# Down's rank inputs on column halves, one weight piece outside the ring, and mask tiles placed between token tiles

**Trace summary.** How to read it: one execution, slowest core, us unless ns; L and a number is a source line. 1 busy time by engine, 2 the same in 40 slices (tenths; PEclk the granted TensorE clock), 3 DMA queues, 4 the chain that set the end, 5 groups by cost and what they waited for, 6 DMA issues and landing times.

```text
span 3916.2 us, 42260 instructions; the slowest of 8 cores (3870.5 to 3916.2 us)
## 1 busy us (share of the span) xinstructions
PE 3843.2 (98%) x17770; PEld 1699.9 (43%) x17770; DVE 1009.9 (26%) x1184; ACT 671.9 (17%) x643; POOL 306.5 (8%) x574
## 2 busy tenths in 40 slices
PE   7999999999999999999999999999999999999999
PEld 3444444444444444444444444444444444444444
DVE  2522345333222421122211122211212112122114
ACT  1335553455410321000000000000000000000001
POOL 1000000000000000000000000001000010000000
PEclk8889999999999999999999999999999999999999
DMA  7464445545565544446344645347353455634444
GB/s 111 65 109 74 75 72 78 81 76 79 108 137 81 114 73 80 78 74 123 69 76 81 127 76 112 72 76 140 64 122 66 82 107 98 123 67 76 78 84 125
DMA packets 94416, 353.16 MB, mean 90 GB/s; under 512 B 10510, under 2 KB 14862, under 8 KB 88342
## 3 DMA queue, kind: packets, MB, share of 16 engines
q0 software_dynamic: 84064, 293.38, 45.2%
q1 hardware_dynamic: 10166, 57.07, 4.6%
HBM read 631.02 MB, written 12.73 MB: 164 GB/s over the span
## 4 chain that ended last, share of the span: by engine, by line
PE 94%; DVE 2%; ACT 2%; issue 1%; DMA 1%; DVEq 0%; POOL 0%; ACTq 0%; POOLq 0%
PE PS L620 67%; PE PS L855 18%; PE PS L683 3%; PE PS L640 2%; PE PS L896 1%; PE PS L810 1%; PE PS L839 1%; ACT GU L1020 1%; DVE ACC L1101 1%; PE PS L823 1%; DMA HOMEL<-wstream 1%; PE PS L709 0%; DVE XB L1230 0%; ACT L1003 0%; DVE GU L1191 0%
## 5 line engine op out<-in xcount | busy, mean ns | idle before, releaser
L620 PE MATMUL PS<-XA,RINGF 128*128 128x512 bf16 x4224 | 921.9, 379 | 6.4 <-ACT GU L1020 6.4
L620 PE MATMUL PS<-U,RINGA 128*128 128x512 bf16 x3200 | 711.4, 387 | 0.0
L620 PE MATMUL PS<-XB,RINGF 128*128 128x512 bf16 x2944 | 642.8, 379 | 6.5 <-ACT GU L1020 6.5
L620 PEld LDWEIGHTS PS<-XA,RINGF 128*128 128x128 bf16 x4224 | 408.9, 98 | 510.3 <-issue 24.9
L620 PEld LDWEIGHTS PS<-U,RINGA 128*128 128x128 bf16 x3200 | 317.9, 99 | 393.3 <-issue 67.5
L620 PEld LDWEIGHTS PS<-XB,RINGF 128*128 128x128 bf16 x2944 | 284.6, 98 | 362.6 <-issue 24.9
L855 PE MATMUL PS<-RINGF,GU 128*128 128x512 bf16 x1672 | 365.9, 380 | 16.4 <-DVE XB L1230 9.3
L620 PE MATMUL PS<-XA,RINGA 128*128 128x512 bf16 x1664 | 377.6, 392 | 0.0
L511 POOL DMA_DIRECT2D RINGF<-wstream x352 | 188.0, 537 | 2363.4 <-PE PS L896 1191.6
L1101 DVE TENSOR_TENSOR ACC<-ACC,PS 128x1024 f32<-128x1024 f32 (+1 forms) x104 | 118.2, 1136 | 709.4 <-PE PS L823 494.5
L1020 ACT ACTIVATE GU<-PS 128x1024 bf16<-128x1024 f32 x44 | 45.1, 1025 | 1386.7 <-PE PS L896 1386.7
(11 more groups left out here) (146 smaller groups left out, 1999.8 us busy)
## 6 DMA issues: line engine op xcount, KB each, us to landing
RINGF<-wstream POOLq DMA_DIRECT2D x304, 512.0 KB, 6.4
RINGA<-wstream POOLq DMA_DIRECT2D x96, 640.0 KB, 7.1
RINGA<-wstream POOLq DMA_DIRECT2D x52, 512.0 KB, 6.2
XB<-x1t SPq DMA_DIRECT2D x16, 1024.0 KB, 15.1
RINGF<-wstream POOLq DMA_DIRECT2D x40, 384.0 KB, 4.6
XA<-x1t SPq DMA_DIRECT2D x12, 1024.0 KB, 15.2
ACC<-xn SPq DMA_DIRECT2D x8, 1024.0 KB, 31.2
out<-ACC SPq DMA_DIRECT2D x8, 1024.0 KB, 3.8
```

The source lines that it names most:

```text
L620: mm = e.matmul(PS[s][:, n0:n0 + HALF], buf[:, o + k * 128:o + k * 128 + 128], rhs(k)[:, n0:n0 + HALF], start=(k == 0), stop=(k == kb - 1 ...
```

**Starting point.**

| | us |
|---|---|
| time, median of 3 (3881.5 to 3882.38) | 3881.72 |
| the profiled execution's own time | 3917.71 |
| its span (slowest core, core 2) | 3916.2 |
| fastest core of that execution (core 6) | 3870.5 |
| TensorE busy in the span | 3843.2 (98%) |
| VectorE busy | 1009.9 (26%) |
| ScalarE busy | 671.9 (17%) |

**Reference program.**

```python
x = layernorm(x + attn(x))     # left * RG-LRU(conv(x Wr)), then Wo; 2048 -> 2560 -> 2048
# ffn on x; 8 experts f, rank inputs of 64 = 8 (k) x 8 (r)
def _fused_linear(x, W, qa, qb, scale, w):
    out = x @ W.T
    a = jnp.einsum('th,krh->tkr', x, qa)
    b = jnp.einsum('tkr,khr->tkh', a, qb)
    mix = jnp.einsum('tkh,tk->th', b, w)
    return out + scale[None, :] * mix
def expert(...):
    xe = x + w @ muW.T                                  # the mask-up
    gate = silu(_fused_linear(xe, gW, gqa, gqb, gs, w)) # 2048 -> 1408
    up = _fused_linear(xe, uW, uqa, uqb, us, w)
    return _fused_linear(gate * up, dW, dqa, dqb, ds, w) # 1408 -> 2048
y = jnp.einsum('fth,tf->th', outs, scalar)
sh = silu(x @ sh_gate_W.T) * (x @ sh_up_W.T) @ sh_down_W.T
x = layernorm(x + y + sh)
```

**Modification.** Three things. The rank inputs of an expert pair are computed with stationary tiles of 64 columns, one written to PSUM partitions 0 to 63 and one to 64 to 127, in turns. The piece `("wo", 3, 3)` gets a place of its own and is loaded ahead of the pieces of column chunk 1. The mask tiles of chunk c+1 are issued in Down between the token tiles at the end of chunk c (three) and the start of chunk c+1 (one); VectorE's additions follow the same order. In the first chunk three mask tiles stand ahead, and VectorE scales QBD after the first four additions.

```diff
             def dqa(ins, f=f, h=h):
-                a = np.zeros((KB_I, 128, 128), np.float32)
-                a[:, :, h * 64:h * 64 + 64] = gf(ins, "L0_ffn_down_qa", f).reshape(64, II).T.reshape(
-                    KB_I, 128, 64)
-                return a.transpose(1, 0, 2).reshape(128, KB_I * 128)
-            P.append((("dqa", p, h), 128, KB_I * 128, dqa))
+                a = gf(ins, "L0_ffn_down_qa", f).reshape(64, II).T.reshape(KB_I, 128, 64)
+                return a.transpose(1, 0, 2).reshape(128, KB_I * 64)
+            P.append((("dqa", p, h), 128, KB_I * 64, dqa))
...
+        HOME_W = at("HOMEW", 2560, BF16, O_XB + 24576)
...
+                elif key == ("wo", NC_ - 1, 3):
+                    where[key] = (HOME_W, 0, None)
+                    landed[key] = (homew_in, 16)
...
             for c in range(NC_):
-                for i in range(4):
-                    load(("wo", c, i), ("wo", c, i) if i < 3 else
-                         ("wo", c, 3) if c < NC_ - 1 else ("wo3", NT - 1))
+                if c == 1:
+
+                    e.wait_ge(lr_ready, KB_H)
+                    load(("wo", NC_ - 1, 3))
+                for i in range(4 if c < NC_ - 1 else 3):
+                    load(("wo", c, i), ("wo", c, i) if i < 3 else ("wo", c, 3))
...
                     for h in (0, 1):
                         wait_piece(e, ("dqa", p, h))
-                        buf, o, _ = where["dqa", p, h]
-                        for k in range(KB_I):
-                            e.wait_ge(gu_ready, gu_nth(2 * p + h, k))
-                            for n0 in (0, HALF):
-                                mm = e.matmul(PS[s][:, n0:n0 + HALF], buf[:, o + k * 128:o + k * 128 + 128],
+                    for k in range(KB_I):
+                        e.wait_ge(gu_ready, gu_nth(2 * p + 1, k))
+                        for n0 in (0, HALF):
+
+                            for h in (0, 1):
+                                buf, o, _ = where["dqa", p, h]
+                                mm = e.matmul(PS[s][h * 64:h * 64 + 64, n0:n0 + HALF],
+                                              buf[:, o + k * 64:o + k * 64 + 64],
                                               gu_(2 * p + h, k)[:, n0:n0 + HALF],
-                                              start=(h == 0 and k == 0), stop=(h == 1 and k == KB_I - 1))
+                                              start=(k == 0), stop=(k == KB_I - 1))
                     mm.then_inc(ready[s], 1)
...
                 for c in range(NC_):
-                    if nxt is not None:
-                        for i in range(4):
-                            mask(nxt, 4 * c + i)
+                    if nxt is not None and c == 0:
+                        for i in range(3):
+                            mask(nxt, i)
...
+                            if i == 0 and t == 1 and nxt is not None:
+                                mask(nxt, 4 * c + 3)
+                            if i == 5 and p != "s":
+                                if t == NT - 1:
+                                    mm.then_inc(eaten, 1)
+                                if c == 0 and t == 0:
+                                    e.wait_ge(aw_ready, 3 * p + 3)
+                                    e.wait_ge(qbd_ready, p + 1)
+                                mm = low(s, n0, t, c)
+                            if i == 5 and t % 2 == 1:
                                 mm.then_inc(ready[s], 1)
+
+                                if nxt is not None and c < NC_ - 1 and t > 1:
+                                    mask(nxt, 4 * (c + 1) + (t - 3) // 2)
...
+                if nxt is not None:
+                    for i in range(4):
+                        xe_(nxt, i)
+                if p != "s":
                     e.wait_ge(qbd_in, 16 * (p + 1))
                     e.wait_ge(scd_in, 32 * (p + 1))
                     e.tensor_mul(QBD[:], QBD[:], SC[:]).then_inc(qbd_ready, 1)
                 for c in range(NC_):
-                    if nxt is not None:
-                        for i in range(4):
-                            xe_(nxt, 4 * c + i)
-                        if c == 2:
-                            scale_qb(nxt)
+                    if nxt is not None and c == 2:
+                        scale_qb(nxt)
...
+                        if nxt is not None and c < NC_ - 1 and j:
+                            xe_(nxt, 4 * (c + 1) + j - 1)
+                    if nxt is not None and c < NC_ - 1:
+                        xe_(nxt, 4 * (c + 1) + 3)
```

More of the change, by code:

```diff
@@ L343, in build_kernel @@
         homex_in = [sem("homex_in%d" % i) for i in range(4)]
+        homew_in = sem("homew_in")
         x0_in = [sem("x0_in%d" % i) for i in range(8)]
```

**Estimate beforehand.** TensorE, 98% busy, was taken to bound the kernel everywhere; 17 us (rank inputs) + 13 (chunk changes) + 4 (output projection) = 34 us off 3881.7 gave about 3848 us, range 3840 to 3867.

**Outcome.** The kernel now needs 1.0% less time.

The changed kernel took 0.9897 of the time of the kernel before (95% interval 0.9873 to 0.9921). The changed kernel took 3841.09 and 3842.72 us, the one before 3881.5 to 3882.38 us. So about 3842 against 3882: 40 us less.

A forecast was written before the change was run, and what follows sets the result against it.

The forecast's parts named there:

- The size of the overlap: Down's rank inputs: a pair costs 4.9 us at full overlap, about 6 at the row-half ratio; 15 to 19 us saved.
- No wait for the last block of activations: Down's rank inputs: the second expert's last block is wanted only after ten others, so no wait for it expected.
- The mask tiles: Down's chunk changes: 1.36 us idle twelve times mostly goes, some 0.7 stays behind the shared expert; with first chunks 13 us.
- the three parts: Rank inputs of Down 17 us, chunk changes 13 us and output projection 4 us, summed to 34 us off.
- The piece outside the ring: Output projection: its 5.4 us wait for the last ring piece goes, nearer 3 on a quieter core, so 4 us.
- The other side: Rank inputs: halves run serially, each switch stalls 0.1 us, 176 times, plus late x reload: about 3885 us; slower 0.03.
- A late reload of x: Part of the strongest way to the other side: a late x reload takes back the rest of the gain; about 3885 us.

The follow-up runs named there:

- the halves and the new start: Kernel before with Down's rank inputs on column halves in turns, plus only the start-of-Down part of the new mask and VectorE order: 3860.28 to 3861.95 us (ratio 0.9942).

**Why the prediction was right.**

The kernel was forecast at 3848 us and took about 3842; TensorE was busy for 98% of the span before and after, and nearly all that was taken out of its sequence came off the end (39 us of stages, 38.0 us of span on the average of cores 4 to 7).

**The main cause of the outcome is that two matmuls on different column halves of TensorE run at the same time.** The rank inputs of Down took 9.3 us a pair and take 4.6 us, four times: 19 of the 40 us. With the same narrow tiles issued one expert after the other the stage took 8.5 us and the kernel 3856.65 to 3858.92 us, so it is the taking of turns that pays, not the narrower tile. With only the rank inputs changed, to column halves in turns, the kernel took 3865.73 to 3867.46 us against 3880.13 to 3885.07. The second cause is the new order of the mask tiles and of VectorE's work, 15.5 us; the third the piece outside the ring, 4.5 us.

*The size of the overlap.* The forecast left open whether column halves overlap fully (4.9 us) or as the low-rank product's row halves seemed to (four matmuls in 0.54 us, by which a stage takes 6 us), and took 17 us in all. It was full overlap: pairs follow at 0.22 us. The low-rank group is only four matmuls long, and what it has beyond 2 x 0.22 us is 0.1 us a group, not a lower rate; reading a rate off so short a group was the small error. The Trainium skill, page "TensorEngine Tiling (Array Packing)", section "Theoretical Speedup", states up to twice the speed for a dimension of at most 64. The trace agrees: 9.3 to 4.6 us.

*No wait for the last block of activations.* Expected and so. VectorE finished it at 2629.99 us on core 6, 1.0 us before the first matmul that reads it started (2631.02).

*The mask tiles.* Forecast 13 us, measured 15.5 on the average of cores 4 to 7, and 15 to 16 us off the kernel's time with that part alone. The mechanism was right: the 1.36 us of idle at each of the nine chunk changes of the pairs fell to some 0.3 us. For the shared expert's three changes 2 us were forecast; 1.2 us came off its column work, with one more mask tile of 0.43 us inside it, so 1.6. The starts of a pair's Down (last rank input to first column product) fell from 4.6 to 3.4 us, of which 0.43 us is a mask tile that now lies inside the column work; what shortened them is that VectorE's scaling of QBD, 1.23 us, no longer stands ahead of the first addition.

The term that was missing is the clock. Behind the long start of Down, TensorE's granted clock fell (0.62 in one 4 us window of core 6) in 5 of 12 pairs, for some 1.6 us each, about 2 us a core; without it the part would measure 13.4. The forecast took 1.36 us at each change and 0.8 us at each start for all there was. With the start shortened it fell in none of 24 pairs. The forecast also treated the three parts as a plain sum, and they are not: with only the rank inputs shortened the clock fell in 23 of 24 pairs and took back 2 to 3 of their 19 us (16 us off the kernel). With only the start of Down reordered besides, it fell in one pair of 24, whose start had stayed long (4.5 us, by a late reload of x); the time was 3860.28 to 3861.95 us.

*The piece outside the ring.* Forecast 4 us, by the wait of 3 to 5 us alone; 4.5 us came off that stage on the average. The mechanism needs two corrections, and that the figure was met is in part luck. The wait (3.1 to 5.4 us on cores 4 to 7) was followed by a stretch at a lower clock: 25 matmuls took 7.2 to 8.4 us, where 25 at a spacing of 0.216 us take 5.6, so 1.6 to 2.9 us more went with the wait. Against that, TensorE now waits 2.3 us for the normalised tile that the first transpose reads, 1.3 us more than it waited for such tiles before, and behind that wait the clock falls on four of the eight cores, for 1.6 us. The two nearly cancel: some 2.2 us gained and 2.1 lost beside the wait itself. With the piece alone the mean of the eight cores' spans fell by 5.2 us and the kernel, which is its slowest core, by about 7 (3874.12 to 3877.48 us); why the slowest core came closer to the mean stays open.

*The other side.* Column halves running one after the other with a stall at each switch did not happen: pairs follow at 0.22 us. A late reload of x did, but small. On core 6 the first addition to the reloaded x started right behind VectorE's own work (at 2633.30 us, after the step that ended at 2633.22). On cores 0 and 4, VectorE waited 0.7 us in all for the reload, and their starts of Down took up to 3.9 us where the others took 3.4 or 3.5. No core waited for it in the kernel before, nor with only the rank inputs or only the mask order changed; it takes both to bring the addition that early.

The sum: 19 + 15.5 + 4.5 = 39 against 17 + 13 + 4 = 34 forecast.

**What to carry to other kernels.**

Where a stationary tile has columns of zeros so that two products may share an output tile, give each product its own 64 columns and issue the two in turns: neighbours on different columns took the time of one here. When TensorE is full, list its short waits one by one and check the granted clock in the few microseconds behind each: here waits of 2 to 5 us cost 1.6 to 2.9 us more where the clock fell behind them. Measure parts together as well as apart, since shortening the work ahead of a wait can lower the clock behind it. And put work that nobody waits for, as the scaling of QBD, behind the work that TensorE waits for.

**What the runs showed of the hardware.**

- The clock depends on a little. From the last rank input to the first column product 4.6 us passed, of which some 2.6 us idle. When the stage ahead took 4.6 us, the clock fell behind that stretch in 23 of 24 pairs. When the stage ahead took 9.3 us, it fell in 5 of 12 pairs on cores 4 to 7 of the kernel before and in 8 of 24 with the piece alone, where all 8 were first pairs. When the stretch took 3.4 to 4.1 us, it fell in none: none of 24 behind 9.3 us, none of 24 in the changed kernel and none of 23 with the halves and the new start. The length of the stretch is shown to matter; why the shorter stage ahead makes the fall more frequent, and why the first pair has most of them otherwise, was not tested.
- Even the wait that is left can bring it on. On core 2 of the changed kernel, behind the wait for the normalised tile (windows, as above):

```profile
1252.00:1256.00 4.00, 1.77 (x9) 0.59 (x6) 1.81 (x4) 3.46 (x5) 0.00 (x0) 1.00 1.05 208
1256.00:1260.00 4.00, 3.74 (x22) 2.58 (x24) 2.13 (x3) 3.32 (x4) 0.00 (x0) 0.58 0.19 37
```

- With the same narrow tiles issued one expert after the other, TensorE started the first matmuls of the second expert's group beside the last ones of the first's, though the program had them behind. The Trainium skill, page "TensorE: Matmul & The Clock Gate", section "The mechanism", states that matmuls start and end in program order; where one group on the left columns is followed by one on the right, the starts in this trace do not (2640.18 for the second group's first, 2640.82 for the first group's last), and the stage of 8.5 instead of 9.3 us bears that out.
